# Attention decay exponents built in row and column groups of TensorE, a new instruction order, and waits written bank first

## The chip, the core and the metric

One core of one Trainium2 chip runs the whole program. The metric is the device time of one execution in microseconds: 2255.4 us, the median of three runs of the kernel before (2251.21 to 2259.74). The profile is of one execution that took 2251.96 us; its span from the first instruction to the last is 2249.8 us.

## The reference, cut to what matters

The input is 16 batches of 256 tokens by 128 channels, and four residual layers follow each other: a state-space attention with 32 heads (`attn_a`), a transformer block with 8 experts (`ffn`), a gated shift mixer (`attn_b`), and the same transformer block again. The change is inside the first layer:

```python
gc = jnp.cumsum(g, axis=1).transpose(0, 2, 1)
diff = jnp.where(causal, gc[:, :, :, None] - gc[:, :, None, :], -jnp.inf)
decay = jnp.exp(diff)
lam_ts = jnp.take_along_axis(lam.transpose(0, 2, 1, 3), lvl[None, None], axis=3)
att = qk * decay * lam_ts
y = jnp.einsum('bhts,bshp->bthp', att, v) + D_res
```

`lvl` is a fixed 256x256 table that names, for each pair of tokens, one of nine levels by nested halves. So log(decay * lam * dt) is, per head, a sum of something that depends on t and the level, and something that depends on s. The kernel forms this exponent for all (s, t, head) by matrix products with tables of 0, 1 and -1e30, and takes its exponential.

## The kernel before, in words

Work on a batch is cut into 303 named steps ("hops"), such as `weigh.3` or `tail1.2` (`tail` of the second transformer block, step 2). The string `PERIOD` lists all of them once, each with a lag: `up1.2+5` in turn i works on batch i-5. Five or six batches are thus in work at a time, and a turn of the list is passed once per batch. Every engine walks the same list and issues its own part of each hop, in that order; semaphores link the engines. PSUM has 8 banks: before, the steps of layer one take banks 0 to 3 (named psA) in turn, the others banks 4 to 7 (psB) in turn (`banks_of`). A bank's semaphore `filled` counts what TensorE wrote, `drained` what was read out again.

The steps that matter here:

- `gates` 0 to 6: per-token gates. In step 6 VectorE splits the part of the exponent that depends on s into three bf16 pieces (`s_parts`, L1181 to L1189), and GpSimd splits the levels' part into three (`c_parts`, L1443 to L1449), which go through DRAM (`lvl`: 38 loads on SyncE's queue) into the rows of `low` and `high`.
- `place`: TensorE turns `s_parts` (L618, two transposes), and VectorE copies them into `high_sel` (L1196 to L1198).
- `weigh.k`: k = 0 to 3 is the first block of 128 tokens t (tt = 0) for 8 heads each, k = 4 to 7 the second (tt = 1), which has a tile s for the earlier block too. Each half tile of 64 t by 8 heads fills one bank: one product over 117 rows and 512 columns (L670), and, where s and t are in one block, two over 125 rows and 256 columns (L674). That is 24 instructions of L670 and 32 of L674 per batch.
- `wexp` (ScalarE, L987) takes the exponential out of the bank, `prod` (VectorE, L1237) multiplies with `qk`, `own` (GpSimd, L1516) forms the diagonal term, `sum` (TensorE, L687 transposes of `own`, L694 products with X, two column groups of 64) adds up, `gated` (VectorE, L1245) reads that out.
- Elsewhere: `smax` (L760) works with 32-row operands in the four row groups of the array, `ep` (L798) with 9 columns in the four column groups; `tail` steps 1 and 2 (L815/L816 and L822/L823) have a copy by ScalarE between them (L1038); `gates.2` is L599.

A matmul of fp32 stands in the trace as two records. An instruction's waits: TensorE's weight load carries one of them, and the others stand ahead of it as a semaphore instruction, which the views don't list.

Of the kernel before, what the change touches and what calls it, by code (L numbers as in the profile page):

```python
# [73 lines left out]
def high_row(t, node):  # L74
    return OFF_HIGH + 3 * (NHI * t + node)


def shape_constants():
    c = {}
    c["ident"] = np.eye(P, dtype=np.float32)  # L80
    c["tri"] = np.triu(np.ones((P, P), np.float32))
    low = np.zeros((P, NQ, P), np.float32)
    for q in range(NQ):
        for r in range(QT):
            low[OFF_MASK + r, q, q * QT + r:] = NEG
        for k in range(LOW):
            for j in range(QT >> (k + 1)):
                s0 = q * QT + (j << (k + 1))
                for part in range(3):
                    low[OFF_NODE + part * NODES + node_row(k, j), q, s0:s0 + (1 << k)] = 1.0  # L90
    c["low_sel"] = low.reshape(P, NQ * P)
    hi = np.zeros((P, NT + 1, P), np.float32)
    for t in range(NT):
        for part in range(3):
            for node, (s0, s1) in enumerate(((0, QT), (2 * QT, 3 * QT), (0, 2 * QT))):
                hi[high_row(t, node) + part, t, s0:s1] = 1.0
            hi[OFF_TOP + part, NT, :] = 1.0
    c["high_sel"] = hi.reshape(P, (NT + 1) * P)
    ind = np.zeros((P, H), np.float32)
    for r in range(3 * H):  # L100
        ind[r, r % H] = 1.0
    c["head_ind"] = ind
# [1466 lines left out]
```

## Time and profile before

| | |
|---|---|
| median of 3 runs | 2255.4 us |
| profiled execution | 2251.96 us, span 2249.8 us |
| TensorE (PE) busy | 2033.1 us, 90% of the span |
| weight loads (PEld) | 1544.7 us, 69% |
| VectorE (DVE) | 1781.8 us, 79% |
| ScalarE (ACT) | 1519.9 us, 68% |
| GpSimd (POOL) | 922.2 us, 41% |
| granted TensorE clock, mean | 0.967 of full speed |

Busy matmul time is a union of modelled intervals; what a group of matmuls really takes is read from one start to the next start in the timeline. The row "[1.70 <-ACT attnT L1038]" says that the engine idled 1.70 us before this instruction and that ScalarE's write of attnT ended it; "<-issue" means that no releaser is seen on the instruction itself. Between the fill of the pipeline and its drain the kernel repeats one turn.

### The profile page before, as it was taken

The page shows a single profiled execution, that of the slowest core. Times are in us where ns is not written, and L with a number is a line of the kernel's source. Part 1 is how long each engine was busy: PE and PEld are TensorE (multiplying, and loading weights), DVE is VectorE, ACT ScalarE, POOL GpSimd, SP SyncE. Part 2 cuts the span into 40 slices and gives each one's busy share as a digit, 9 for nine tenths or more (in the row PEclk, how much of TensorE's full clock was granted, in tenths as well). Part 3 has the DMA queues.
Part 4 walks back from the last instruction along what each step waited for, and adds up shares of the span by engine and source line. Part 5 has one row for each costly group of instructions (what it writes and reads, how often), then busy time and mean ns, then how long its engine had stood idle before and what let it go on. Part 6 is the DMA issues. An engine that isn't in the chain of part 4 may idle for free.

```text
span 2249.8 us, 48192 instructions
## 1 busy us (share of the span) xinstructions
PE 2033.1 (90%) x16832; PEld 1544.7 (69%) x16832; DVE 1781.8 (79%) x4431; ACT 1519.9 (68%) x3173; POOL 922.2 (41%) x1203
## 2 busy tenths in 40 slices
PE   4879889999999999999999999999999999987756
PEld 2657667676767777676777777686777777664544
DVE  7767888988888888988888888988898888754533
ACT  3556667778686867768686867868685867744323
POOL 5212353626254453625254453625354453523231
PEclk9889999999999999999999999999999999998778
DMA  5020121120212122120212222120212222121010
GB/s 157 14 51 9 50 53 51 45 55 18 60 38 54 53 53 54 45 56 15 57 41 54 53 54 54 37 54 25 52 47 54 51 53 52 35 57 46 5 45 6
DMA packets 202207, 104.85 MB, mean 47 GB/s; under 512 B 126488, under 2 KB 188064, under 8 KB 196800
## 3 DMA queue, kind: packets, MB, share of 16 engines
q1 hardware_dynamic: 201968, 101.78, 19.6%
q8 instruction: 136, 2.23, 0.4%
q14 instruction: 103, 0.84, 0.1%
HBM read 67.90 MB, written 33.55 MB: 45 GB/s over the span
## 4 chain that ended last, share of the span: by engine, by line
PE 64%; DVE 10%; issue 4%; ACT 4%; POOL 2%; DMA 1%; SPq 0%; DVEq 0%; POOLq 0%; ACTq 0%
PE psB L869 10%; PE psB L857 9%; PE psA L694 6%; PE psA L719 5%; PE psB L798 5%; PE psA L629 5%; PE psA L670 3%; DVE nmax L1285 3%; PE psB L783 2%; PE psA L687 2%; PE psA L674 2%; PE psB L784 2%; PE psB L760 2%; PE psA L652 2%; DVE work L1210 1%
## 5 line engine op out<-in xcount | busy, mean ns | idle before, releaser
L1285 DVE TENSOR_REDUCE nmax<-psB 128x2 f32<-128x512 f32 x512 | 317.2, 682 | 51.5 <-PE psB L760 48.5
L1210 DVE SCALAR_TENSOR_TENSOR work<-psA,c_conv_w,work 128x255 f32<-128x255 f32 (+2 forms) x810 | 329.2, 473 | 16.1 <-ACT work L950 15.7
L629 PE MATMUL psA<-xnT_a,c_w_in 128*128 128x256 f32 x1088 | 297.7, 406 | 19.2 <-DVE work L1210 8.8
L1421 POOL TENSOR_SCALAR var_eps<-lnmv 128x2 f32<-128x2 f32 x128 | 40.4, 316 | 632.7 <-DVE lnmv L1094 631.4
L857 PE MATMUL psB<-x1T,c_w 128*128 128x256 f32 x1024 | 282.6, 399 | 7.2 <-ACT hid L1056 5.8
L1033 ACT ACTIVATE pt<-psB 128x512 f32<-128x512 f32 x512 | 264.5, 608 | 26.6 <-PE psB L784 26.4
L869 PE MATMUL psB<-c_w,hid 128*128 128x128 f32 x2048 | 275.0, 282 | 2.1 <-ACT pt L1033 1.9
L869 PEld LDWEIGHTS psB<-c_w,hid 128*128 128x128 f32 x2048 | 258.6, 195 | 20.6 <-issue 8.7
L1056 ACT ACTIVATE hid<-psB,c_b 128x256 f32<-128x256 f32 x496 | 212.3, 485 | 85.9 <-PE psB L857 83.8
L1237 DVE TENSOR_TENSOR att<-att,QK 128x1024 f32<-128x1024 f32 x192 | 251.2, 1341 | 10.1 <-ACT att L987 9.7
L987 ACT ACTIVATE att<-psA 128x512 f32<-128x512 f32 x384 | 200.1, 608 | 76.2 <-PE psA L670 69.6
L629 PEld LDWEIGHTS psA<-xnT_a,c_w_in 128*128 128x128 f32 x1088 | 202.1, 201 | 62.7 <-DVE work L1210 15.6
L1366 DVE SCALAR_TENSOR_TENSOR ff<-psB,w_e,ff 128x128 f32<-128x128 f32 x512 | 155.7, 345 | 95.0 <-PE psB L869 92.1
L857 PEld LDWEIGHTS psB<-x1T,c_w 128*128 128x128 f32 x1024 | 180.5, 196 | 52.8 <-ACT hid L1056 16.2
L1516 POOL TENSOR_TENSOR own<-X,ccoef 128x512 f32<-128x512 f32 x128 | 159.1, 1253 | 112.6 <-PE psA L694 64.5
L694 PE MATMUL psA<-att,X 128*64 128x128 f32 x3072 | 199.9, 280 | 0.0
L694 PEld LDWEIGHTS psA<-att,X 128*64 128x64 f32 x3072 | 168.5, 139 | 22.0 <-issue 22.0
L950 ACT ACTIVATE work<-psA,conv_b,c_conv_w 128x256 f32<-128x256 f32 x270 | 138.0, 561 | 31.7 <-PE psA L629 31.2
L1500 POOL TENSOR_TENSOR O_sb<-O_sb,hid 128x256 f32<-128x256 f32 x128 | 100.3, 784 | 114.8 <-DVE hid L1391 109.0
L798 PE MATMUL psB<-pt,V 128*9 128x256 f32 x2048 | 135.8, 380 | 4.7 <-ACT pt L1033 4.6
L970 ACT ACTIVATE Z<-psA,c_b_in 128x256 f32<-128x256 f32 x256 | 111.2, 473 | 38.7 <-PE psA L629 38.4
L670 PE MATMUL psA<-high,high_sel 117*128 117x512 bf16 x384 | 126.4, 384 | 11.8 <-DVE Z L1245 9.9
(243 smaller groups left out, 4174.9 us busy)
## 6 DMA issues: line engine op xcount, KB each, us to landing
qk_scr<-qparts SPq DMA_DIRECT2D x128, 192.0 KB, 2.6
q_stack<-qk_scr SPq DMA_DIRECT2D x96, 192.0 KB
k_stack<-qk_scr SPq DMA_DIRECT2D x32, 576.0 KB
q_max<-qk_scr SPq DMA_DIRECT2D x256, 32.0 KB, 1.8
k_max<-qk_scr SPq DMA_DIRECT2D x256, 32.0 KB, 1.8
lvl_scr<-work SPq DMA_DIRECT2D x32, 192.0 KB, 7.4
low<-lvl_scr SPq DMA_DIRECT2D x256, 1.5 KB
c_w_in<-in_in_wT SPq DMA_DIRECT2D x1, 2176.0 KB, 9.7
```

Of the source, the lines that this page charges most:

```text
L629: e.matmul(t[:, 0:T], w_in[:, first + j * P:first + (j + 1) * P], xnT_a[:, :], start=True, stop=True).then_inc(filled[b], 1)
L670: m = e.matmul(bv, sel[0:R_HIGH, :], high_buf[0:R_HIGH, c:c + 64, h0:h0 + HG], start=True, stop=not diag, skip_group_check=True)
L694: m = e.matmul(t[j * HD:(j + 1) * HD, f * P:(f + 1) * P], X[:, s, fc + j * HD:fc + (j + 1) * HD], att[:, 2 * f + j, :], start=False, stop= ...
L798: m = e.matmul(t[32 * j:32 * j + AD + 1, 0:T], V9[:, kt, 4 * g + j, :], pt[:, j % 2, :], start=(kt == 0), stop=(kt == NT - 1), skip_group_ ...
L857: e.matmul(t[:, 0:T], w_1[:, k, j * P:(j + 1) * P], x1T_b[lay][:, :], start=True, stop=True).then_inc(filled[b], 1)
L869: m = e.matmul(t[:, i * P:(i + 1) * P], hb[:, j, i * P:(i + 1) * P], w_2[:, 2 * k + j, :], start=(j == 0), stop=(j == 1))
L987: e.activation(att[:, :, c:c + 64], t[:, :].rearrange("p (t h) -> p h t", h=HG), ACT.Exp).then_inc(drained[b], 1)
L1033: e.activation(pt_b[a % PTS][:, :, :].rearrange("p h q -> p (h q)"), t[:, :], ACT.Exp, scale=float(AD) ** -0.5).then_inc(drained[b], 1)
L1056: e.activation(hid_b[lay][k % 2][:, j, :], t[:, 0:T], ACT.Relu, bias=b_1[:, 2 * k + j:2 * k + j + 1]).then_inc(drained[b], 1)
L1210: m = e.scalar_tensor_tensor(out=cv[:, back:], in0=t[:, 0:T - back], scalar=conv_w[:, c, tap:tap + 1], in1=cv[:, back:], op0=ALU.mult, op1 ...
L1237: e.tensor_tensor(att[:, :, :], att[:, :, :], bc(QK[:, kq, :], 1, HG), ALU.mult).then_inc(att_done, 1)
L1285: e.tensor_reduce(nmax[:, i, p0:p0 + 2], t[:, :].rearrange("p (h k) -> p h k", k=T), AX.X, ALU.max).then_inc(drained[b], 1)
```

## The change

Three things change together.

1. The exponents. The rows of `high` are laid out in four groups of 32 partitions, one per 32 rows of the array, with the masks of later quarters as rows of their own. For tt = 0 a unit issues two products of 64 rows and 512 columns in the two halves of the array, for tt = 1 four products of 32 rows and 512 columns in its four row groups, each into a bank of its own. The products with `low` shrink to 32 stationary columns, one per quarter of the s range, and their four outputs lie at four column groups: four instructions of 256 columns per unit. To feed this, GpSimd spreads `s_parts` into `s_wide` by six copies of 128x96 at the end of `gates.6`, `place` becomes eight transposes, and VectorE reads them out by one copy of 1024 columns. The loads of `lvl` become 39.
2. A new `PERIOD`: the hops stand in another order in many places, and each names the banks it uses after an @, any of the 8.
3. In TensorE's code the line that waits for the bank moves ahead of the line that waits for the operand at 18 places (52 hops of a turn, with `place`). In `sum`, the wait for `prod` moves from ahead of the transposes to ahead of each tile's products.

```diff
 PERIOD = """
-prod0.2+2 own0.1+2 gated0.0+2 gates0.2+1 sum0.1+2 down1.2+5 fn1.1+4 ocopy0.0+3 ep0.0+3 own0.2+2 acc1.2+5 q1.0+4
...
+xt0.5+1@4 fn1.0+3 prod0.2+1 up1.3+4@03 relu1.3+4 own0.1+1 gated0.0+1 gates0.2+0@57 down1.2+4@1 own0.2+1 exps0.0+2
+acc1.2+4 es0.0+2@3627 sum0.1+1@4 fn1.1+3@0 prod0.3+1 sum0.2+1@5 gates0.3+0 own0.3+1 weigh0.4+1@2716 gated0.1+1
...
                 elif what == "place":
...
-                    e.wait_ge(s_ready, n + 1)
-                    if u:
-                        e.wait_ge(drained[b], u)
+                    if u:
+                        e.wait_ge(drained[b], u)
+                    e.wait_ge(s_spread, n + 1)
                     for i in range(NT):
-                        m = e.transpose(tb[0:3 * H, i * P:(i + 1) * P], s_parts[:, i, :, :].rearrange("p a h -> p (a h)"),
-                                        ident_bf[:, :])
+                        for hg in range(H // HG):
+                            c = (i * (H // HG) + hg) * P
+                            m = e.transpose(tb[:, c:c + P], s_wide[:, i, hg, :, :].rearrange("p g r -> p (g r)"), ident_bf[:, :])
...
-                    for s in range(tt + 1):
-                        diag = s == tt
-                        sel = high_sel[tt if diag else 2]
-                        for half in range(2):
...
-                            m = e.matmul(bv, sel[0:R_HIGH, :], high_buf[0:R_HIGH, c:c + 64, h0:h0 + HG],
-                                         start=True, stop=not diag, skip_group_check=True)
-                            if diag:
-                                for q in (2 * half, 2 * half + 1):
-                                    m = e.matmul(bv[:, q * QT - c:(q + 1) * QT - c, :], low_sel[0:R_LOW, q, :],
...
+                    for half, row in ((0, 64), (1, 0)) if tt == 0 else ((0, 0), (0, 32), (1, 64), (1, 96)):
...
+                        rows = slice(row, row + (32 if tt else 64))
+                        if u:
+                            e.wait_ge(drained[b], u)
+                        m = e.matmul(bv, placed[rows, tt, hg, :], high_buf[rows, :, h0:h0 + HG],
+                                     start=True, stop=off, skip_group_check=True)
...
+                    for q in range(NQ):
+                        bv, b = bvs[q // 2]
+                        m = e.matmul(bv[q * QT:(q + 1) * QT, (q % 2) * QT:(q % 2 + 1) * QT, :], low_sel[0:R_LOW, :],
+                                     low_buf[0:R_LOW, tt * P + q * QT:tt * P + (q + 1) * QT, h0:h0 + HG],
...
                 elif what == "sum":
...
-                    e.wait_ge(att_done, 12 * n + tile_index(0, tt, hg, tt) + 1)
...
                     for s in range(tt + 1):
                         att = att_b[tile_index(n, tt, hg, s) % ATTS]
+                        e.wait_ge(att_done, 12 * n + tile_index(0, tt, hg, s) + 1)
...
                 elif what == "tail" and k == 2:
                     t, b, u = bank(hop)
+                    if u:
+                        e.wait_ge(drained[b], u)
                     e.wait_ge(*empty(("tail", lay, n, 1)))
-                    if u:
-                        e.wait_ge(drained[b], u)
...
                 elif what == "place":
...
-                    e.tensor_copy(high_sel[0][0:3 * H, :], tb[0:3 * H, 0:P]).then_inc(*own.step())
-                    e.tensor_copy(high_sel[1][0:3 * H, :], tb[0:3 * H, P:T]).then_inc(*own.step())
-                    e.tensor_copy(high_sel[2][0:3 * H, :], tb[0:3 * H, 0:P]).then_inc(drained[b], 1)
+                    e.tensor_copy(placed[:, :, :, :].rearrange("p i k s -> p (i k s)"), tb[:, :]).then_inc(drained[b], 1)
...
                 elif what == "gates" and k == 6:
...
+                    e.wait_ge(s_ready, n + 1)
+                    for i, g, src in ((1, 0, 0), (1, 1, 1), (1, 2, 0), (1, 3, 1), (0, 0, 0), (0, 2, 0)):
+                        m = e.tensor_copy(s_wide[:, i, :, g, 0:SROWS].rearrange("p k (a h) -> p k a h", h=HG),
+                                          s_parts[:, src, :, :].rearrange("p a (k h) -> p k a h", h=HG))
+                        m.then_inc(*((s_spread, 1) if (i, g) == (0, 2) else own.step()))
```

How the instructions stand. First TensorE at a unit of the second block of tokens, before (two transposes of `tail0.1` and a `sum` follow):

```order
L808 MATMUL psB<-c_ident,O_sb 128x128 [waits drained5,drained4]
L808 MATMUL psB<-c_ident,O_sb 128x128 x3
L808 MATMUL psB<-c_ident,O_sb 128x128 [waits drained6]
L808 MATMUL psB<-c_ident,O_sb 128x128 x3
L670 MATMUL psA<-high,high_sel 128x512 [waits drained0]
L670 MATMUL psA<-high,high_sel 128x512 [waits drained1]
L670 MATMUL psA<-high,high_sel 128x512 [waits drained2]
L674 MATMUL psA<-low,low_sel 128x256 x2
L670 MATMUL psA<-high,high_sel 128x512 [waits drained3]
L674 MATMUL psA<-low,low_sel 128x256 x2
L815 MATMUL psB<-c_ident,ff 128x128 [waits drained7,drained6]
L816 MATMUL psB<-c_ident,ff 128x128
```

And the same engine there in the changed kernel (`weigh` is L657 and L665, `tail0.1` L807/L808, `v` L738, `tail0.2` L814; drained0 to drained7 are the banks' semaphores, psB0 being bank 4):

```order
L686 MATMUL psA<-att,X 64x128 [waits att_done]
L686 MATMUL psA<-att,X 64x128 x7
L807 MATMUL psB<-c_ident,ff 128x128 [waits drained3,drained7]
L808 MATMUL psB<-c_ident,ff 128x128
L657 MATMUL psA<-high,placed 128x512 [waits drained1]
L657 MATMUL psB<-high,placed 128x512 [waits drained6]
L657 MATMUL psB<-high,placed 128x512 [waits drained4]
L657 MATMUL psA<-high,placed 128x512 [waits drained3]
L665 MATMUL psB<-low,low_sel 32x256 x2
L665 MATMUL psA<-low,low_sel 32x256 x2
L738 MATMUL psA<-c_Wv,srcT 128x128 [waits drained0]
L739 MATMUL psA<-c_Wv,srcT 128x128
```

L674 gave way to four short instructions of 32 output partitions, all four of L657 come first, and `v` and `tail0.2` follow closely on the unit.

Second, TensorE at `tail1.1` and `tail1.2`, before (L629 is `zgate`, L815/L816 is `tail1.1`, L822/L823 `tail1.2`):

```order
L629 MATMUL psA<-xnT_a,c_w_in 128x256 [waits drained3]
L815 MATMUL psB<-c_ident,ff 128x128 [waits drained6,drained5]
L816 MATMUL psB<-c_ident,ff 128x128
L822 MATMUL psB<-c_Wo,attnT 128x128 [waits drained7,drained6]
L823 MATMUL psB<-c_Wo,attnT 128x128
L629 MATMUL psA<-xnT_a,c_w_in 128x256 [waits drained0]
L629 MATMUL psA<-xnT_a,c_w_in 128x256 [waits drained1]
```

And in the changed kernel, where L617 is `zgate` and L626/L630 are `qk`:

```order
L617 MATMUL psA<-xnT_a,c_w_in 128x256 [waits drained3]
L617 MATMUL psB<-xnT_a,c_w_in 128x256 [waits drained6]
L807 MATMUL psB<-c_ident,ff 128x128 [waits drained0,drained5]
L808 MATMUL psB<-c_ident,ff 128x128
L617 MATMUL psB<-xnT_a,c_w_in 128x256 [waits drained7]
L617 MATMUL psB<-xnT_a,c_w_in 128x256 [waits drained4]
L626 MATMUL psA<-work 128x128 [waits silu_done,drained1]
L626 MATMUL psA<-work 128x128 x2
L630 MATMUL psA<-ones_f,bc_prod 128x1 [waits bc_product]
L630 MATMUL psA<-ones_f,bc_prod 128x1
L814 MATMUL psB<-c_Wo,attnT 128x128 [waits drained5,drained4]
L815 MATMUL psB<-c_Wo,attnT 128x128
```

`zgate` and `qk` now stand between the two `tail` steps. The semaphores in brackets have changed places too: before, the bank's own (drained7 for psB3 here) is named first and the operand's last; now it is the other way round.

Third, GpSimd at the end of `gates.6`, before:

```order
L1443 CAST work<-work 128x2x256 [waits cl_ready]
L1445 TENSOR_TENSOR work<-work 128x2x256 [waits pool_step]
L1447 CAST work<-work 128x2x256 [waits pool_step]
L1449 TENSOR_TENSOR work<-work 128x2x256 [waits pool_step]
L1516 TENSOR_TENSOR own<-X,ccoef 128x512 [waits filled2]
L1516 TENSOR_TENSOR own<-X,ccoef 128x512 [waits filled3]
```

And in the changed kernel (L1433 to L1439 are the split of the levels, L1446 the spread, L1515 `own`):

```order
L1433 CAST work<-work 128x2x256 [waits cl_ready]
L1435 TENSOR_TENSOR work<-work 128x2x256 [waits pool_step]
L1437 CAST work<-work 128x2x256 [waits pool_step]
L1439 TENSOR_TENSOR work<-work 128x2x256 [waits pool_step]
L1446 COPY s_wide<-s_parts 128x4x24 [waits s_ready,filled1]
L1446 COPY s_wide<-s_parts 128x4x24 x5
L1515 TENSOR_TENSOR own<-X,ccoef 128x512 [waits filled4]
L1515 TENSOR_TENSOR own<-X,ccoef 128x512 [waits filled2]
```

The six copies stand between the split and `own.6`, and the first of them waits for VectorE's `s_ready`.

## Rows read from the trace of the kernel before

**Rows 1.** Chain of waits: its shares by line, then its steps (start us, us, engine, line)
```profile
by line: PE psB L869 10.2%; PE psB L857 8.9%; PE psA L694 6.4%; PE psA L719 4.7%; PE psB L798 4.6%; PE psA L629 4.6%; issue 4.4%; PE psA L670 2.8%; DVE nmax L1285 2.6%; PE psB L783 2.3%; PE psA L687 2.2%; PE psA L674 1.9%; PE psB L784 1.8%;
...
327.81 3.77 PE psA L719 x32
...
1974.67 3.77 PE psA L719 x32
```

**Rows 2.** Windows: us, busy of PE, PEld, DVE, ACT, POOL, then clock, DMA; the sum's turn is 960.00:1086.72
```profile
1067.71:1074.05 6.34, 5.98 (x68) 4.04 (x66) 6.27 (x7) 4.02 (x10) 6.12 (x6) 1.00 0.69 175
1074.05:1080.38 6.33, 6.33 (x69) 5.58 (x68) 6.26 (x12) 1.98 (x5) 3.99 (x3) 1.00 0.18 50
...
sum 126.72, PE 121.32 PEld 93.23 DVE 110.07 ACT 94.68 POOL 57.57; mean PE 6.07 PEld 4.66 DVE 5.50 ACT 4.73 POOL 2.88
```

**Rows 3.** Timeline of PE, weighing units of token blocks 0 and 1: start us, busy us
```profile
1040.56 0.38 PE L670 MATMUL psA<-high,high_sel 117*128 117x512 bf16 x1
1040.78 0.38 PE L674 MATMUL psA<-low,low_sel 125*128 125x256 bf16 x2
...
1041.44 0.60 PE L652 MATMUL psA<-c_ident,work 128*128 128x128 f32 x4
...
1079.43 0.81 PE L670 MATMUL psA<-high,high_sel 117*128 117x512 bf16 x3
...
1080.74 0.27 PE L815 MATMUL psB<-c_ident,ff 128*128 128x128 f32 x1
...
1080.96 0.60 PE L687 MATMUL psA<-c_ident,own 128*128 128x128 f32 x4
```

**Rows 4.** Timeline of PE around the row maxima (L760) and attention times V (L798)
```profile
1004.75 1.05 PE L798 MATMUL psB<-pt,V 128*9 128x256 f32 x16
1005.74 1.13 PE L857 MATMUL psB<-x1T,c_w 128*128 128x256 f32 x4
...
1009.80 1.89 PE L629 MATMUL psA<-xnT_a,c_w_in 128*128 128x256 f32 x8
...
1011.53 0.27 PE L815 MATMUL psB<-c_ident,ff 128*128 128x128 f32 x1
...
1014.15 1.03 PE L629 MATMUL psA<-xnT_a,c_w_in 128*128 128x256 f32 x4
1015.11 0.40 PE L760 MATMUL psB<-k_max,q_max 32*128 32x256 bf16 x8
1015.44 2.00 PE L629 MATMUL psA<-xnT_a,c_w_in 128*128 128x256 f32 x8
```

**Rows 5.** Timeline of PE and DVE, the step place
```profile
1031.09 0.28 PE L618 MATMUL psA<-ident_bf,s_parts 128*96 128x128 bf16 x2 [0.28 <-DVE work L1210]
1031.21 1.08 PE L888 MATMUL psB<-srcT,c_w_mix 128*128 128x256 f32 x4
...
1032.22 0.21 DVE L1196 COPY high_sel<-psA 96x128 bf16<-96x128 bf16 x1
1032.36 0.21 DVE L1197 COPY high_sel<-psA 96x128 bf16<-96x128 bf16 x1
```

**Rows 6.** Timeline of ACT, POOL and PE around L822 and L687, with their idle time
```profile
1013.16 0.39 ACT L1038 ACTIVATE attnT<-psB 128x256 f32<-128x256 f32 x1
...
1013.60 0.49 PE L822 MATMUL psB<-c_Wo,attnT 128*128 128x128 f32 x2 [1.70 <-ACT attnT L1038]
...
1048.66 1.04 POOL L1516 TENSOR_TENSOR own<-X,ccoef 128x512 f32<-128x512 f32 x1
...
1049.81 0.63 PE L687 MATMUL psA<-c_ident,own 128*128 128x128 f32 x4 [0.97 <-issue]
```

**Rows 7.** Timeline of POOL and DVE at the end of the step gates
```profile
1075.22 1.04 POOL L1516 TENSOR_TENSOR own<-X,ccoef 128x512 f32<-128x512 f32 x1
...
1075.34 1.00 DVE L1189 TENSOR_TENSOR s_parts<-work,s_parts 128x64 bf16<-128x64 f32 x1
```

**Rows 8.** One line of POOL: duration ns min/median/max, first and last start, forms
```profile
L1472 POOL CAST qparts<-qkf x64: 396/396/1273, 135.4 to 2169.2; 128x256 bf16<-128x256 f32 x64
```

More of the change, by code:

```diff
@@ L81, in shape_constants @@
     c["tri"] = np.triu(np.ones((P, P), np.float32))
[L82 to L102, printed above, removed]
+    low = np.zeros((P, QT), np.float32)
+    for r in range(QT):
+        low[OFF_MASK + r, r:] = NEG
+    for k in range(LOW):
+        for j in range(QT >> (k + 1)):
+            s0 = j << (k + 1)
+            for part in range(3):
+                low[OFF_NODE + part * NODES + node_row(k, j), s0:s0 + (1 << k)] = 1.0
+    c["low_sel"] = low
+    place = np.zeros((P, 2, 4, ROWG), np.float32)
+    rows = np.zeros((4, ROWG, 2, H), np.float32)
+    for g in range(4):
+        for r in range(SROWS):
+            rows[g, r, :, r % HG::HG] = 1.0
+    for g, r, _, t0, _, span in HIGH:
+        s0, s1 = span or (0, P)
+        place[s0:s1, t0 // P, g, r:r + 3] = 1.0
+    for g, r, t, q in MASKS:
+        place[(q + 1) * QT:, t, g, r] = NEG
+        rows[g, r, q % 2, :] = 1.0
+    c["place"] = place.reshape(P, 2 * P)
+    c["high_rows"] = rows.reshape(P, 2 * H)
     before = np.zeros((P, NE, NE), np.float32)
@@ L153, in hop_words, with hop_banks @@
         name, rest = word.split(".")
-        step, n = rest.split("+")
+        step, n = rest.split("@")[0].split("+")
         yield name[:-1], int(name[-1]), int(step), int(n)
+def hop_banks(text):
+    for word in text.split():
+        name, rest = word.split(".")
+        if "@" in rest:
+            yield (name[:-1], int(name[-1]), int(rest.split("+")[0])), tuple(int(b) for b in rest.split("@")[1])
 def order():
@@ new lines, in _ @@
+                    for half, row in ((0, 64), (1, 0)) if tt == 0 else ((0, 0), (0, 32), (1, 64), (1, 96)):
+                        off = row in (0, 64) and tt == 1
+                        t, b, u = bank(hop, half if off or tt == 0 else 2 + half)
+                        bv = t[:, :].rearrange("p (t h) -> p t h", h=HG)
+                        rows = slice(row, row + (32 if tt else 64))
[3 more added lines that the diff above has]
+                                     start=True, stop=off, skip_group_check=True)
+                        if off:
+                            m.then_inc(filled[b], 1)
+                        else:
+                            bvs.append((bv, b))
@@ L1425, in _ @@
                     if hop == ("gates", 0, 0, 0):
[L1426 removed]
                         e.wait_ge(gates_loaded, 16 * len(gates_consts))
[L1428 to L1429 removed]
+                        for q in range(2):
+                            e.tensor_copy(high_buf[:, q * QT:(q + 1) * QT, :], bc(high_rows[:, q, :], 1, QT)).then_inc(*own.step())
                 elif what == "gates" and k == 5 and n == 0:
```

192 lines of the change are left out of this document (85 added, 107 removed).

## The prediction

> **What bounds the kernel now.** I read the chain of waits first. Its share by line names TensorE in nearly every place, and it repeats: the first 32-record step of L719 in a turn starts at 327.81 us and, 13 turns later, at 1974.67 [rows 1]. A turn is (1974.67 - 327.81) / 13 = 126.7 us. The reader should see that the 13 equal turns are 1647 us of a span of 2249.8, with 328 us of filling ahead and 275 us of draining behind, and that a saving has to be made per turn. Then the windows, which cut one turn into 20 stretches: in their sum TensorE is busy 121.3 of 126.7 us, VectorE 110.1, ScalarE 94.7, GpSimd 57.6 [rows 2]. So TensorE is the bound, with 5.4 us of idle time and some more in gaps that the modelled ends hide, and VectorE follows 11 us behind it. In two stretches of 6.3 us, where the units of the second token block run, VectorE is busy 6.27 and 6.26 us [rows 2]: there it is as tight as TensorE. Last the timeline, start to start, for the price of one unit.
>
> **The change part by part.**
>
> *The products.* A unit of the first block takes 1041.44 - 1040.56 = 0.88 us from its start to the next instruction's, one of the second 1080.74 - 1079.43 = 1.31 us [rows 3]. Four of each: 8.76 us per turn. One product of 512 columns takes 1040.78 - 1040.56 = 0.22 us, so one of 256 columns 0.11. The new unit costs 0.22 + 0.11 = 0.33 us if its instructions in different groups of the array really run together, whichever block it is. Two steps of this kernel do that already. L760, eight products of 256 columns in four row groups, takes 1015.44 - 1015.11 = 0.33 us, where one after the other they would take 8 x 0.11 = 0.88 [rows 4]. L798, 16 records in four column groups, takes 1005.74 - 1004.75 = 0.99 us, where a full-array fp32 record of 256 columns takes (1011.53 - 1009.80) / 8 = 0.216, so 3.46 us serially [rows 4]. L760 is two rounds of four at 0.11, L798 four rounds of four at 0.216, and both take about 0.11 us more than their rounds. So 8 units become 8 x 0.33 = 2.64 us.
>
> *The change of grouping.* That 0.11 us is a price. Ahead of L760, four records of L629 take 1015.11 - 1014.15 = 0.96 us instead of 4 x 0.216 = 0.865 [rows 4]: 0.095 us go each time the array passes from one grouping to another. Counted down the order of one turn, there are 52 such passages before and 66 after, since a unit now goes from rows to columns and often out again: 14 x 0.095 = +1.33 us.
>
> *place.* Two transposes take 1031.21 - 1031.09 = 0.12 us [rows 5]; eight take 0.48: +0.36 us on TensorE. VectorE's three copies of 128 columns start 0.14 us apart [rows 5]; one of 1024 columns takes 8 x 0.14 = 1.1 us instead of about 0.5: +0.6 us, between 0 (if it takes no longer than the three) and +1.2. It stands between the taps, where VectorE has the slack of the turn's other stretches; without that cover it would add its 0.6.
>
> TensorE's own sum is -8.76 + 2.64 + 1.33 + 0.36 = -4.4 us per turn.
>
> *What else the order moves.* Two idle stretches go. L822 waited 1.70 us for ScalarE's copy of attnT [rows 6]; now `zgate` and `qk` stand in that gap. ScalarE reads `zgate` ahead of the copy, so I leave 0.4 us: -1.3. L687 after L599 waited 0.97 us [rows 6]; now a `down` stands there: -1.0. `tail0.2` however now follows `tail0.1` by a unit and `v` only, while ScalarE has four exponentials ahead of the copy: +0 to +1.5 us, I take +0.7. Other hops moved in the same way and I can't see their waits; -1 to +2 us, taken as +0.7.
>
> *The waits.* The code says bank first, operand last. The order's rows name the bank first before, and the operand first after, so the wait that stands on the weight load is now the bank's, and the operand's stands alone ahead of it. The trace shows both kinds. L822 carried its operand: the copy ends at 1013.16 + 0.39 = 1013.55, the product starts at 1013.60, 0.05 us later. L687's `own` stood alone (so its idle time says "issue"): the end at 1048.66 + 1.04 = 1049.70, the product at 1049.81, 0.11 later [rows 6]. At most 52 x 0.06 = 3.1 us per turn if every operand were late, 0 if none is; the rows show a handful of late ones, +0.3. The wait that `sum` moves behind its transposes can only help where `prod` is late; 0 to -0.5, taken as 0.
>
> *The spread.* Six GpSimd copies of 96 columns. The nearest row is 0.40 us for 256 columns at best, 1.27 at worst [rows 8]: 2.4 to 7.6 us. Queued behind them is `own.6`, and `sum.6` waits for that. `s_ready` comes at 1075.34 + 1.00 = 1076.34, `own.6` started at 1075.22 and takes 1.04 [rows 7], so it would end between 1079.8 and 1085.0, where `sum.6` began at 1080.96 [rows 3]: 0 to 4 us late, the low end being nearer to rows of that size. The 39th load where there were 38 I cost at nothing: in the order SyncE issues the last of them behind `q0.1`, far ahead of `weigh.0`; without that cover `weigh.0` would wait for it.
>
> Net of the last three parts: -1.3 - 1.0 + 0.7 + 0.7 + 0.3 = -0.6 us per turn.
>
> *The sum.* The products are on the chain for 2.8% + 1.9% = 4.7% of the span [rows 1], 106 us, of the 16 x 8.76 = 140 that they take: three quarters. A saving in them shows by between three quarters and all of it, since what is not on the chain today lies close to it; I take nine tenths: 16 x 4.4 x 0.9 = 63 us. The idle time counts in the 13 turns: 8 us. From the profiled execution's 2251.96 us, 71 less is 2181; the median of the runs stands 3.4 us higher, so 2184 us.
>
> What the Trainium skill says on this agrees in kind and differs in size: "TensorE: Matmul & The Clock Gate", section "Measured speedup vs the span model", has 3.07 times for four row tiles of 512 columns, and not 4. By that figure the four products of a second-block unit would take 4 x 0.22 / 3.07 = 0.29 us (an estimate from that page) instead of 0.22, and the result would be 16 x 4 x 0.07 = 4 us higher. L760's row, once its passage of 0.095 is taken off, is nearer to full overlap.
>
> **The rivals.**
>
> 1. *The readers set the pace.* In the stretch of the second block VectorE is full (6.27 and 6.26 of 6.3 us) while TensorE has gaps [rows 2], so what TensorE saves there, 4 x (1.31 - 0.33 - 0.19) = 3.2 of the 4.4 us, only becomes waiting for `prod` and `gated`. Against it: over the whole turn VectorE has 16 us of slack, and the new order puts `v`, `tail0.2` and `down` among the units. Left are 1.2 + 0.6 = 1.8 us per turn, 16 x 1.8 = 29: 2226 us. The Trainium skill's page "TensorEngine Tiling (Array Packing)", section "PSUM Bottleneck", states this as a rule: tiling speeds up TensorE but not the read-out of PSUM, which may become the limit. Whether it holds is seen in VectorE's share of the turn.
> 2. *The change doesn't do what it says, and GpSimd is late.* The waits are the wrong way round in the order's rows, and `own.6` is queued behind the spread. If the copies took 1.27 us each and every operand were late, 4 + 1 us (a third of the 3.1) would cancel the 5.0 saved: 2255 us, no change. Against it: GpSimd is busy for 57.6 of 126.7 us, and the copies are small.
> 3. *The groups don't run together here* (slower). Unlike L760 the unit feeds 64 rows or writes 32 columns from 125 rows, each to banks of its own. If the products ran one after another, they would cost what they do now, 8.76 us in all (the columns are the same), and the 14 passages and `place` come on top: +1.7 us per turn, 15 x 1.7 = 25: 2280 us. It decides from the point where the eight units take over 8.76 - 1.69 = 7.1 us instead of 2.64, under 1.25 instructions at a time. L760 and L798 speak against it.
>
> **How the numbers follow.** The forecast 0.62, its own range 2154 to 2202 (16 x 4.4 = 70 us and the 8, and 13 x 1.8 = 23 for one more idle stretch like L822's gone; or three quarters of the 70 and nothing else). Rival 1 0.22, rival 2 0.08, rival 3 0.08. No change means within 0.5%, 2244 to 2267 us, about what three runs of this kernel can tell. Faster: 0.62 + 0.22 = 0.84; same 0.08; slower 0.08. The range of 8 in 10 leaves out rivals 2 and 3 and a little at either end: 2146 to 2238 us.
>
> **What would show it.** In the changed profile a unit's products should start within 0.02 us of each other, and 0.5 to 0.6 us should pass from its first to the next step; the turn should be about 122 us, with TensorE near 117 and VectorE near 111 of it. Rival 1 shows as a turn of about 125 us with longer waits of TensorE for `prod` or `gated`; rival 2 as waits of L678 for `own.6` and many short "issue" gaps; rival 3 as starts 0.2 us apart within a unit. The prediction is wrong if the turn doesn't shorten by at least 2 us, or if it shortens by over 8, which would mean that the order's gain was the larger part.

## The result, and the profile after

The changed kernel takes 2225.95 us (median of 4 runs, 2222.42 to 2229.10) against 2256.93 us before (4 runs, 2251.21 to 2259.74) in the same comparison: a ratio of 0.9865, 95% interval 0.9839 to 0.9892. It is faster by 1.35%, with an interval clear of 1: by 31 us, where I forecast 71. The profiled execution took 2223.85 us, its span is 2222.1.

The first view is the windows, for two neighbouring turns of after (us, then busy time of TensorE, its weight loads, VectorE, ScalarE and GpSimd with their counts, the granted clock, DMA share, GB/s). They answer to [rows 2].

```profile
820.74:946.51 125.77, 119.44 (x1063) 90.88 (x1059) 112.05 (x273) 94.24 (x199) 58.37 (x80) 1.00 0.23 48
946.51:1073.88 127.37, 121.08 (x1063) 92.34 (x1059) 112.73 (x274) 94.25 (x199) 58.36 (x80) 0.99 0.21 47
```

A turn is 125.77 us, not 122, and some turns are 127.37. TensorE's sum is 119.4 us where I had about 117, and VectorE's rose by 2 us (110.1 before). Cut as in [rows 1], the span gives: start of the fourth turn 452.5 before and 441.9 after, the next twelve turns 1522.1 and 1511.7, the rest 275.2 and 268.5. Filling and draining brought 10.6 + 6.7 = 17 us; the twelve turns brought 10.4, where the forecast had 12 x (63 / 16 + 8 / 13) = 55. Filling and draining gave about what the forecast left for them, 71 - 55 = 16 us; what went wrong is in the turn.

The timeline of TensorE shows one unit of the second block in after (start us, busy us); it answers to [rows 3].

```profile
1056.32 0.39 PE L657 MATMUL psA<-high,placed 32*128 32x512 bf16 x2
1056.33 0.39 PE L657 MATMUL psB<-high,placed 32*128 32x512 bf16 x1
1056.33 0.38 PE L657 MATMUL psA<-high,placed 32*128 32x512 bf16 x1
1056.65 0.29 PE L665 MATMUL psA<-low,low_sel 125*32 125x256 bf16 x4
1056.87 0.33 PE L800 MATMUL psB<-c_ident,O_sb 128*128 128x128 f32 x1
```

The four groups start within 0.01 us, and 0.55 us pass to the next step, of the 0.5 to 0.6 expected. The products work as forecast. Adding, over one turn without a low clock in each kernel (from 1086.67 us before, from 694.99 after), what passes from each step's start to the next one's, the two product lines went from 9.17 to 4.68 us, the waits at L822 and L599 of [rows 6] from 2.30 and 2.20 to 0.56 and 1.08. Against that `place` went from 0.12 to 0.90, the row maxima (L752) from 3.72 to 6.07, the sums of attention times X (L686) from 11.70 to 12.44. All other lines together rose by some 2.4 us. The turn lost 0.96. The waits of TensorE in after (engine, line, what ended the wait: us in total over the execution, times, longest) name the new ones; the two rows behind them are the same waits before:

```profile
PE psB L752 <- DVE x L1302: 15.2, 12, 1.3
PE psB L752 <- DVE nmax L1276: 15.1, 27, 1.8
...
PE psB L807 <- DVE ff L1294: 12.7, 17, 1.5
```

```profile
PE psB L760 <- DVE nmax L1285: 8.8, 22, 2.5
...
PE psB L815 <- DVE ff L1303: 4.1, 4, 1.4
```

All three wait for VectorE. L752 (the row maxima's products) waits for banks that VectorE hasn't emptied, of a residual sum (`x`) or of earlier row maxima (`nmax`), and L807 (`tail0.1`) for its operand `ff`. VectorE is late there: in the turn from 946.51 us it has no idle time of over 0.25 us between 1046 and 1072 us, and `prod` takes longer. The page's groups of `prod` (x192 | busy us, mean ns | idle before), before and then after:

```profile
L1237 DVE TENSOR_TENSOR att<-att,QK 128x1024 f32<-128x1024 f32 x192 | 251.2, 1341 | 10.1 <-ACT att L987 9.7
```

```profile
L1228 DVE TENSOR_TENSOR att<-att,QK 128x1024 f32<-128x1024 f32 x192 | 283.2, 1502 | 6.0 <-ACT att L980 4.7
```

The same instruction became 0.16 us longer on average. Where, the timeline of GpSimd and VectorE shows, ahead of the last units of the turn:

```profile
1059.66 1.31 POOL L1446 COPY s_wide<-s_parts 128x96 bf16<-128x96 bf16 x6 [0.44 <-DVE s_parts L1184]
1060.93 3.03 POOL L1515 TENSOR_TENSOR own<-X,ccoef 128x512 f32<-128x512 f32 x2
```

```profile
1060.90 4.13 DVE L1228 TENSOR_TENSOR att<-att,QK 128x1024 f32<-128x1024 f32 x2
...
1065.36 2.34 DVE L1228 TENSOR_TENSOR att<-att,QK 128x1024 f32<-128x1024 f32 x2
```

The pair of `prod` beside the two `own` takes 4.13 us, the next pair, with GpSimd idle, 2.34. The spread stands ahead of `own.6` in GpSimd's queue and has pushed `own.6` and `own.7` exactly onto the ninth and tenth `prod`.

Last, the ends of both turns (windows of 2.5 us, columns as above):

```profile
815.74:818.24 2.50, 0.99 (x11) 0.53 (x11) 2.50 (x8) 0.00 (x0) 0.00 (x0) 1.00 0.99 84
818.24:820.74 2.50, 2.50 (x45) 1.95 (x42) 2.50 (x5) 0.00 (x0) 0.00 (x0) 1.00 1.09 100
1066.38:1068.88 2.50, 1.23 (x17) 0.69 (x13) 2.50 (x7) 0.00 (x0) 0.00 (x0) 1.00 0.91 194
1068.88:1071.38 2.50, 2.26 (x21) 1.71 (x21) 2.50 (x5) 0.00 (x0) 0.00 (x0) 0.64 1.09 82
1071.38:1073.88 2.50, 2.50 (x35) 2.12 (x31) 1.49 (x4) 0.00 (x0) 0.00 (x0) 0.68 0.74 84
```

In each of the 11 turns TensorE is idle for over half of one such stretch, while VectorE is full. In 4 of them the granted clock then falls from its upper level to its lower one (1.00 is 2.4 GHz, 0.50 is 1.2) for a part of the next two stretches, whose means are 0.64 and 0.68, and that turn is 1.6 us longer. No turn of before from the fourth on shows that.

### The profile page after: what moved, and what is told of

The parts are those of the page before. It is cut to its first block and busy times, and to the rows that moved or that the text cites. A ratio compares the mean times of both kernels' runs of the same rounds, so it can differ in the third digit from the quotient of the medians.

```text
span 2222.1 us, 48483 instructions
## 1 busy us (share of the span) xinstructions
PE 1985.2 (89%) x16928; PEld 1492.8 (67%) x16928; DVE 1801.5 (81%) x4399; ACT 1512.9 (68%) x3171; POOL 947.8 (43%) x1299
## 5 line engine op out<-in xcount | busy, mean ns | idle before, releaser
L1515 POOL TENSOR_TENSOR own<-X,ccoef 128x512 f32<-128x512 f32 x128 | 165.7, 1310 | 92.6 <-DVE ccoef L1220 32.5
L1201 DVE SCALAR_TENSOR_TENSOR work<-psA,c_conv_w,work 128x255 f32<-128x255 f32 (+2 forms) x405 | 181.7, 475 | 15.8 <-ACT work L943 15.6
L617 PE MATMUL psB<-xnT_a,c_w_in 128*128 128x256 f32 x576 | 177.0, 410 | 14.3 <-DVE work L1201 4.3
L1201 DVE SCALAR_TENSOR_TENSOR work<-psB,c_conv_w,work 128x255 f32<-128x255 f32 (+2 forms) x405 | 179.4, 474 | 1.1 <-ACT work L943 0.7
L1026 ACT ACTIVATE pt<-psA 128x512 f32<-128x512 f32 x288 | 162.5, 610 | 10.9 <-PE psA L776 10.8
L617 PE MATMUL psA<-xnT_a,c_w_in 128*128 128x256 f32 x512 | 155.7, 403 | 14.6 <-DVE hid L1201 7.8
L861 PE MATMUL psA<-c_w,hid 128*128 128x128 f32 x1152 | 161.6, 284 | 5.2 <-DVE nmax L1276 4.6
L988 ACT ACTIVATE att<-Z 128x1024 f32<-128x1024 f32 x64 | 62.4, 1046 | 151.0 <-DVE Z L1236 151.0
L861 PEld LDWEIGHTS psA<-c_w,hid 128*128 128x128 f32 x1152 | 147.3, 195 | 23.6 <-DVE nmax L1276 7.0
L849 PE MATMUL psA<-x1T,c_w 128*128 128x256 f32 x512 | 154.0, 393 | 0.2 <-ACT Z L963 0.2
L1276 DVE TENSOR_REDUCE nmax<-psA 128x2 f32<-128x512 f32 x208 | 136.9, 677 | 19.3 <-PE psA L752 19.3
L1026 ACT ACTIVATE pt<-psB 128x512 f32<-128x512 f32 x224 | 133.2, 619 | 8.5 <-PE psB L776 8.4
L617 PEld LDWEIGHTS psB<-xnT_a,c_w_in 128*128 128x128 f32 x576 | 102.3, 195 | 51.0 <-ACT Z L963 11.2
```

Source lines behind the costliest of these rows:

```text
L617: e.matmul(t[:, 0:T], w_in[:, first + j * P:first + (j + 1) * P], xnT_a[:, :], start=True, stop=True).then_inc(filled[b], 1)
L849: e.matmul(t[:, 0:T], w_1[:, k, j * P:(j + 1) * P], x1T_b[lay][:, :], start=True, stop=True).then_inc(filled[b], 1)
L861: m = e.matmul(t[:, i * P:(i + 1) * P], hb[:, j, i * P:(i + 1) * P], w_2[:, 2 * k + j, :], start=(j == 0), stop=(j == 1))
L1026: e.activation(pt_b[a % PTS][:, :, :].rearrange("p h q -> p (h q)"), t[:, :], ACT.Exp, scale=float(AD) ** -0.5).then_inc(drained[b], 1)
L1201: m = e.scalar_tensor_tensor(out=cv[:, back:], in0=t[:, 0:T - back], scalar=conv_w[:, c, tap:tap + 1], in1=cv[:, back:], op0=ALU.mult, op1 ...
L1276: e.tensor_reduce(nmax[:, i, p0:p0 + 2], t[:, :].rearrange("p (h k) -> p h k", k=T), AX.X, ALU.max).then_inc(drained[b], 1)
```

## The experiments

All ratios are to the kernel before, timed on the same chip in the same comparison. The runs lie on different chips, so one kernel is compared with another by its ratio, not by its us. "Turn" is the median of those of the fourth to the fourteenth turn of the profiled execution that have no low clock, "low" how many of these 11 have one, `prod` the twelve of a turn together, on the mean of the 11 turns, in us.

| kernel | us | ratio, 95% | turn | low | prod |
|---|---|---|---|---|---|
| before | 2256.93 | 1 | 126.72 | 0 | 16.0 |
| after | 2225.95 | 0.9865 (0.9839-0.9892) | 125.77 | 4 | 18.5 |
| n_old_order | 2230.79 | 0.9906 (0.9884-0.9929) | 125.44 | 1 | 16.4 |
| o_new_order | 2208.88 | 0.9801 (0.9778-0.9825) | 125.57 | 0 | 16.9 |
| a_small_own | 2175.37 | 0.9662 (0.9637-0.9687) | 122.21 | 5 | 15.5 |
| b_small_own | 2226.76 | 0.9885 (0.9865-0.9906) | 125.98 | 0 | 15.7 |
| a_waits_back | 2220.53 | 0.9875 (0.9857-0.9893) | 125.75 | 3 | 18.5 |
| a_double | 2221.27 | 0.9872 (0.9853-0.9891) | 125.73 | 4 | 18.5 |
| a_spread_late | 2217.45 | 0.9854 (0.9833-0.9874) | 125.06 | 8 | 16.9 |
| a_own_timed | 2191.92 | 0.9742 (0.9728-0.9757) | 123.42 | 3 | 16.0 |
| a_prod_half | 2171.38 | 0.9638 (0.9618-0.9659) | 121.61 | 8 | 10.3 |
| o_prod_half | 2190.82 | 0.9726 (0.9707-0.9745) | 124.67 | 0 | 8.7 |
| o_own_timed | 2210.64 | 0.9816 (0.9796-0.9836) | 125.53 | 0 | 15.4 |
| a_own_split | 2198.24 | 0.9763 (0.9742-0.9784) | 123.63 | 4 | 17.1 |
| a_fill | 2188.66 | 0.9718 (0.9704-0.9732) | 123.39 | 0 | 15.9 |

**The two halves of the change apart.** Theory A, from the traces: VectorE, held up by GpSimd, sets the turn. n_old_order puts the old PERIOD and the old bank rule into the changed kernel; o_new_order puts the new PERIOD with its banks into the kernel before.

```diff
 (n_old_order, against after)
-PERIOD = """ weigh0.6+2@2610 gated0.4+2 ...
+PERIOD = """ silu0.8+2 place0.0+2 mix1.9+4 ...
-        for j, b in enumerate(banks.get(...)):
+        ring, n = banks_of(*hop)
```

> The new products, place, spread and waits in the old order of steps and with the old banks. Theory A (VectorE, held up by GpSimd's `own` next to `prod` in the new order, and full in the second-block stretch, sets the pace there): the products are worth something by themselves, since in the old order `own` and `prod` meet less; TensorE's 3.5 us per turn come through by a third to a half, 2225 to 2240 us, and `prod` keeps a mean of about 1.34 us. Rival B (the gain is the new order's, the products save nothing): 2250 to 2265 us. Rival C (the products are the gain and the new order costs what is missing): 2190 to 2210 us.

> The old products, place and waits in the new order of steps with its banks. Theory A: TensorE has some 3.5 us more per turn than in the changed kernel, but 2 to 3 us of it go into the waits that it has there for VectorE; `prod` mean near 1.5 us; 2240 to 2260 us. Rival B: 2225 to 2235 us, as the changed kernel. Rival C: 2265 to 2285 us, slower than before.

Measured: 0.9906 and 0.9801. The products (with `place`, the spread and the waits) alone save 0.9%, inside theory A's range; the order alone saves 2.0%, both together 1.35%: in the new order the new products cost 0.6% instead of saving anything, and none of the three cases fits o_new_order. Its turn without the products is 125.57 us, with them 125.77; most of the 0.6% is in the filling and in the low clock, not in this difference. At the place shown above, GpSimd and VectorE of o_new_order read:

```profile
1547.50 1.05 POOL L1497 TENSOR_TENSOR own<-X,ccoef 128x512 f32<-128x512 f32 x1
1550.79 1.34 POOL L1497 TENSOR_TENSOR own<-X,ccoef 128x512 f32<-128x512 f32 x1 [2.24 <-PE psA L675]
```

```profile
1550.01 3.21 DVE L1218 TENSOR_TENSOR att<-att,QK 128x1024 f32<-128x1024 f32 x2
```

Without a spread `own.6` is done ahead of the pair, which takes 3.21 instead of 4.13 us.

**GpSimd's `own` cut, after and before.**

```diff
-  own_b[k % 2] ... [all 64 channels of a head]
+  w = HD if n == 0 and k < 2 else 8
+  own_b[k % 2] ... [:, :, 0:w]
```

(The tile is 64 columns then; where the width is HD the whole tile of 512 is made.)

> The changed kernel with GpSimd's `own` on 64 instead of 512 columns from the second turn on (it leaves out seven eighths of the product X times ccoef; the buffers keep older numbers). Theory A: `prod` falls from a mean of 1.50 us to about 1.3, the units of the second block to 1.21 each; TensorE's wait of 1.3 us for VectorE between the last two `sum` steps goes, and with it the stretches at a lower clock; the turn falls by 1.5 to 3 us, 2180 to 2200 us. Rival D (VectorE's load is not what TensorE waits for; an interlock elsewhere sets the turn): less than 5 us, 2220 to 2226.

> The kernel before with the same cut of `own` (seven eighths of X times ccoef left out from the second turn on). Theory A: here only two of the twelve `prod` of a turn run beside `own` for long, so the cut is worth much less than in the changed kernel: `prod` from 1.34 to about 1.27 us, 0 to 10 us in all, 2245 to 2257. Rival D: the same as in the changed kernel, whatever that is.

Measured: 0.9662 and 0.9885, 2.0 points off the changed kernel's ratio and 1.2 off before's. The turn of after falls by 3.6 us, that of before by 0.7. The first agrees with theory A and was a little more than expected; before's 25 us were expected as 10 at most, of which the turns hold 0.85 x 11 (their means with all turns are 126.92 and 126.07) and the filling 12. Theory A had before's `prod` fall and it hardly did (16.0 to 15.7 us per turn), so before's gain isn't explained by it. The cut also shortens GpSimd, for whose `own` a `sum` waits in before [rows 6]; no run shows what that is worth. The low clock of after didn't go, it moved: now in 5 turns, after another stretch.

**The waits, TensorE's work and the spread's place.**

```diff
 (a_waits_back, 19 places)
-  if u: e.wait_ge(drained[b], u)
   e.wait_ge(xn_ready, n + 1)
+  if u: e.wait_ge(drained[b], u)
 (a_double)
+  for _ in range(2):
       m = e.matmul(bv, placed[rows, tt, hg, :], high_buf[rows, :, h0:h0 + HG], ...)
 (a_spread_late: the six copies as a hop of their own)
-  ... prod0.7+2 own0.7+2 ...
+  ... prod0.7+2 own0.7+2 spread0.0+1 ...
```

> The changed kernel with the order of the two waits as before at all those places; nothing is left out. By the prediction's own price (0.06 us for each late operand, a handful of them per turn) 0 to 0.3 us per turn: 2220 to 2227 us. Rival F (the waits are what separates the changed kernel from the old products in the new order): 2205 to 2214 us.

> The changed kernel with each product of the high rows issued twice, so that TensorE has some 2 to 3 us more work per turn; nothing is left out. Theory A: that time is there as waiting anyway, 2215 to 2235 us, at most 0.6 us per turn. Rival C (TensorE sets the turn, as I forecast): 2 to 3 us per turn, 2256 to 2270 us.

> The changed kernel with the six copies of the spread moved on GpSimd from ahead of `own.6` to behind `own.7`; nothing is left out. Theory A (VectorE sets the pace where the second block's units run, and the spread pushes `own.6` and `own.7` onto the ninth and tenth `prod`): `own.6` starts about 1.7 us earlier in the turn, the ninth `prod` falls from 2.15 to about 1.2 us, TensorE's wait of 1.3 us behind it shrinks and the stretches at a lower clock with it; the mean turn goes from 125.9 to about 125 us, 2205 to 2216 us. Rival E (the spread's place is of no account, and the old products do better in the new order for the way TensorE's own steps fall): within 5 us of the changed kernel, 2221 to 2231.

The waits: 0.9875 against 0.9865, no difference that can be told, and the same turn. Doubling: 0.9872. A turn of it, to be read beside after's 125.77 with 119.44 of TensorE:

```profile
691.12:816.87 125.75, 120.83 (x1087) 91.42 (x1083) 111.35 (x272) 94.33 (x199) 58.32 (x80) 1.00 0.21 47
```

TensorE has more work (1.8 us from start to start) and the turn is the same: its time there is free, rival C is out. The late spread gives 0.9854, by the ratio within 5 us of the changed kernel as rival E had it (its 2217.45 us lie between the two ranges), but not by E's way: the ninth and tenth `prod` fell from 2.15 and 2.06 to 1.25 and 1.28 us and the turn without a low clock to 125.06, as theory A said; then 8 turns instead of 4 have the low clock and take 126.3. So the spread's place costs VectorE 1.7 us per turn. Over the 11 turns 0.7 x 11 = 8 us came of putting it elsewhere, and the clock took back half: its low turns cost 8 x 1.26 = 10 us here and 4 x 1.58 = 6 us in the changed kernel.

**`own` kept off `prod`.**

```diff
-  ... ep0.0+2@3 q1.0+3@0 ocopy0.0+2 up1.4+4@72 own0.4+1 ...
+  ... ep0.0+2@3 own0.4+1 q1.0+3@0 ocopy0.0+2 up1.4+4@72 ...
-  ... prod0.5+1 gates0.6+0 weigh0.5+1@1745 own0.6+1 ...
+  ... prod0.5+1 own0.6+1 gates0.6+0 weigh0.5+1@1745 ...
+  if k == NU - 1: e.wait_ge(att_done, 12 * n + 12)
```

> The changed kernel with GpSimd's `own` kept away from `prod`: `own.4` goes ahead of the first query split, `own.6` ahead of the split of the levels, and `own.7` waits for the turn's last `prod`; nothing is left out. Theory A: the ninth and tenth `prod` fall from 2.15 and 2.06 to 1.2 us, the fifth from 1.59 to 1.2; VectorE gains some 2 us per turn in the stretch where it is full, and the turn falls by 1 to 2.5 us: 2185 to 2212 us. Rival D (an interlock elsewhere): 2220 to 2230 us, or slower if `own.7` comes too late for `sum.7`.

Measured: 0.9742, 1.2% better than the changed kernel, whose work it does in full. The last two pairs of `prod` and GpSimd beside them:

```profile
676.42 2.47 DVE L1228 TENSOR_TENSOR att<-att,QK 128x1024 f32<-128x1024 f32 x2
679.22 2.43 DVE L1228 TENSOR_TENSOR att<-att,QK 128x1024 f32<-128x1024 f32 x2
```

```profile
676.15 3.29 POOL L1446 COPY s_wide<-s_parts 128x96 bf16<-128x96 bf16 x6
681.79 1.04 POOL L1517 TENSOR_TENSOR own<-X,ccoef 128x512 f32<-128x512 f32 x1 [2.36 <-DVE att L1228]
```

The pair that took 4.13 us takes 2.47; now the copies wait (3.29 instead of 1.31 us), which nobody needs soon. The fifth `prod` fell from 1.59 to 1.50 us only, not to 1.2; the sixth instead, from 2.06 to 1.21.

**What are the products worth when VectorE has room?**

```diff
-  e.tensor_tensor(att[:, :, :], att[:, :, :], bc(QK[:, kq, :], 1, HG), ALU.mult)
+  e.tensor_tensor(att[:, 0:HG // 2, :], att[:, 0:HG // 2, :], bc(QK[:, kq, :], 1, HG // 2), ALU.mult)
```

> The changed kernel with `prod` on half of its columns (half of each tile of weights is left unmultiplied). Theory A (VectorE is what the turn waits for): VectorE has some 6 to 9 us less per turn, and the turn falls until TensorE bounds it, 119 to 122 us, 2120 to 2175 us. Rival D: the turn is tied elsewhere and stays above 124 us, 2195 us or more.

> The old products in the new order, with `prod` on half of its columns (half of each tile of weights is left unmultiplied). Theory A: with VectorE relieved, TensorE bounds both this and the changed kernel with the same cut, and the products are worth then what I forecast for them: 2.5 to 4 us per turn, so this is 35 to 60 us above that run. Rival G (the new products save next to nothing even where TensorE is the bound): within 15 us of it.

> The old products in the new order, with GpSimd's `own` moved in the three ways of the earlier run; nothing is left out. Theory A: VectorE gains less here (the ninth `prod` ran alone already), TensorE's longer products show a little: 2196 to 2210 us, against 2192 with the new products. Rival G: 2180 to 2192 us, the new products being of no use even then.

Measured: 0.9638 and 0.9726 with half of `prod`, 0.9816 with `own` moved under the old products. One turn each of a_prod_half and o_prod_half:

```profile
1408.10:1529.70 121.60, 118.26 (x1062) 90.95 (x1058) 103.18 (x274) 94.18 (x199) 53.18 (x80) 1.00 0.22 50
```

```profile
1424.90:1549.24 124.34, 121.36 (x1056) 94.09 (x1052) 100.93 (x276) 94.45 (x199) 50.52 (x74) 1.00 0.23 50
```

The same row of o_new_order, for its VectorE:

```profile
1435.09:1560.47 125.38, 121.91 (x1057) 94.03 (x1053) 110.75 (x275) 94.63 (x199) 55.65 (x74) 1.00 0.21 47
```

With VectorE relieved by 9 to 10 us the changed kernel's turn falls by 4.2 us, the old products' by 0.9 only. Between the two the products are worth 124.67 - 121.61 = 3.1 us per turn, as expected; the times differ by 0.88%, 20 us instead of 35 to 60, since 8 of 11 turns of the first have the low clock (1.65 us each) and the fillings are alike. Moving `own` does nothing under the old products (a turn of 125.53 after 125.57; the 2210.64 us lie just above theory A's range) and makes 2.4 us under the new ones, so with `own` moved the products are worth 125.53 - 123.42 = 2.1 us per turn. That settles what bounds what: with the old products TensorE holds the new order's turn at 125.5; with the new ones VectorE holds it at 125.8.

**One step further, and the clock.** a_own_split adds one wait to a_own_timed; a_fill repeats one product there.

```diff
 (a_own_split, GpSimd, gates.6)
+  e.wait_ge(s_ready, n + 1)
 (a_fill, TensorE, weigh)
+  for _ in range(4 if k in (0, 2) and row == 64 else 1):
       m = e.matmul(bv, placed[rows, tt, hg, :], ...)
```

> The changed kernel with the three moves of `own` and one more: GpSimd's split of the levels waits until VectorE has made its own three parts (`s_ready`), so that VectorE's two casts there take 0.2 us each instead of 1.18; nothing is left out. Theory A (whatever GpSimd does beside VectorE's two-operand work in this stretch is paid by the turn): VectorE 1 to 2 us sooner at the ninth `prod`, which the split may take back in part where it then runs beside `prod`; 2180 to 2192 us. Rival H (the levels' way through memory comes too late for `weigh.0`): slower than 2195 us.

> The kernel with `own` moved, and the first high product of units 0 and 2 issued four times instead of once (1.3 us more work for TensorE per turn, in the stretch where it waits for banks and after which its clock falls in some turns); nothing is left out. Theory K (the idle time that the shorter products leave is what lets the clock fall, and the clock then takes 1.1 us in each such turn): no more turns at a lower clock, all steady turns between 123.3 and 124.3 us, 2185 to 2195 us in spite of the added work. Rival L (the clock falls for another reason; the added work is just added): the low clock stays in a third of the turns and the time is 5 to 15 us longer, 2197 to 2207 us.

a_own_split: 0.9763 against 0.9742, 5 us longer by the ratios and not 0 to 12 us shorter, with intervals that overlap. VectorE's two casts did fall to 0.20 us each (from 0.49 and 1.03 in a_own_timed), but the split of the levels then stands beside the ninth and tenth `prod`:

```profile
678.02 0.61 POOL L1438 CAST work<-work 128x512 bf16<-128x512 f32 x1
678.71 2.01 POOL L1440 TENSOR_TENSOR work<-work 128x512 bf16<-128x512 f32 x1
```

```profile
678.04 3.77 DVE L1228 TENSOR_TENSOR att<-att,QK 128x1024 f32<-128x1024 f32 x2
```

That pair takes 3.77 us, in a_own_timed 2.47. The twelve `prod` rose from 16.0 to 17.1 us, which is what the casts had gained. Rival H has no part in it: in the 11 turns no product of the high rows starts over 0.6 us after the instruction ahead of it, in either kernel. a_fill: 0.9718, with six products more per turn (1.3 us at 0.22 each; from one start to the next the two product lines grew by 0.75 us, since the rest falls into their waits). The windows of a_own_timed and then of a_fill, at the same place of a turn:

```profile
756.35:761.35 5.00, 4.21 (x37) 1.91 (x36) 4.77 (x10) 4.97 (x13) 2.25 (x3) 1.00 0.00 2
761.35:766.35 5.00, 4.66 (x26) 4.18 (x23) 4.06 (x11) 3.20 (x6) 1.56 (x2) 0.66 0.01 2
```

```profile
754.52:759.52 5.00, 4.68 (x37) 2.13 (x34) 4.77 (x10) 4.97 (x13) 2.27 (x3) 1.00 0.01 2
759.52:764.52 5.00, 4.66 (x45) 3.67 (x42) 4.97 (x16) 4.61 (x9) 2.01 (x4) 1.00 0.02 5
```

With the idle time filled the clock stays at its upper level in all 11 turns, and they take 123.4 to 124.0 us; theory K holds at this place of the turn. The five executions of a_fill agree: their mean granted clock is 0.964 to 0.968, that of a_own_timed's five 0.959 to 0.962. (More work alone doesn't do it: a_double, with twice the high products, has the low clock in 4 turns as the changed kernel has.) It is the fastest version that computes everything: 2188.66 us, 1.5% better than the changed kernel by the ratios; the step from a_own_timed is small, with intervals that overlap a little.

## Why the prediction was wrong, step by step

**The products, right.** 0.55 us from a second-block unit's start to the next step was expected and is there. With the passages I had 2.64 + 1.33 = 4.0 us per turn, a saving of 4.8; it is 4.68 after 9.17, a saving of 4.5.

**place, under-sized.** TensorE 0.90 instead of 0.48 us. VectorE's copy, expected at 1.1 us, takes 0.69.

**What else the order moves, half right.** The waits at L822 and L599 shrank as forecast, by 1.7 and 1.1 us. The waits that I couldn't see, taken as +0.7, are more: the row maxima alone wait 2.35 us longer.

**The waits, right.** Whichever wait rides on the weight load, it is worth nothing that can be measured here.

**The spread: the step that failed first.** I had the six copies at 2.4 to 7.6 us and `own.6` 0 to 4 us late, took 0, and asked only whether `sum.6` would wait for it. The copies take 1.31 us, less than I had; `own.6` starts 1.7 us later than it could without them, and what that costs isn't `sum.6`'s wait but VectorE: 1.7 us in the ninth and tenth `prod`. I had treated GpSimd as an engine of its own and `prod` as a fixed 1.2 us, though the trace of before had `prod` at 1191 to 2178 ns in one group. The Trainium skill has the rule, on "SBUF — State Buffer", section "SBUF: two separate sides": a VectorE operation with two SBUF inputs and a GpSimd operation that reads SBUF take a shared port pair as an exclusive lock, and the loser waits for the whole instruction. The trace agrees (4.13 against 2.34 us for a pair of `prod`), and I should have weighed it.

**The sum: the step that failed most.** "A saving in them shows by between three quarters and all of it" came from TensorE's share of the chain before. That share doesn't say how far behind the next bound lies. It lay 1 us behind: with the order's own gain TensorE's limit is already at 125.5 us per turn, and VectorE's is 125.8. So the products' net 3.7 us per turn (4.5 less 0.8 for `place`) had nothing to give, and 2.1 to 3.1 of them appear once `own` is out of the way or `prod` is halved. This is rival 1, which I gave 0.22 and 2226 us. Its signs came in part: a turn of 125.8 us and longer waits of TensorE for VectorE, though for row maxima, `x` and `ff` and not for `prod` or `gated`. My argument against it, 16 us of slack over the turn, was the error: the slack lies where the second block's units are not. That its 2226 us met the measured time is luck: it had 1.8 us in each of 16 turns, and a turn lost 1.0, or 0.6 on the mean of the 11 turns, low clock and all; the 17 us of filling and draining made up for it. The page that I cited with it, the Trainium skill's "TensorEngine Tiling (Array Packing)", section "PSUM Bottleneck", names the read-out of PSUM as what may become the limit. The trace agrees in part: TensorE waits for banks that VectorE has to read, but what makes VectorE late there is `prod`, which reads SBUF (halving it took 4.2 us off the turn). Rival 2's lateness of `own.6` was real, but its price was VectorE's; rival 3 is out by the starts 0.01 us apart.

**What no step had.** With the new products TensorE is idle in short stretches, and the clock falls after some of them: 4 x 1.6 = 6 us in the changed kernel. The three kernels with the old products in the new order show no such turn, but only a_fill tests the cause, and at another place of the turn than the changed kernel's.

Open: the filling. Its fourth turn starts at 430.6 us in o_new_order and at 438 to 442 in the changed kernel and its near copies, which is most of the 18 us between the spans of the two. The low clock appears there too, but none of the runs separates it. Open too is why the cut of `own` made the kernel before 25 us faster.

## What to carry to other kernels

Before a saving on the bound engine is counted, find where the next engine is full, stretch by stretch, and take the saving only up to that limit; doubling the saved work, as a_double did, shows in one run whether it was free. A move on GpSimd can be paid by VectorE, 1.7 us per turn here: look at which of its two-operand instructions on SBUF will stand beside it, and at the spread of durations of one form of instruction. Idle gaps on TensorE can cost more than the gap itself: where the clock fell after one, the turn was 1 to 2 us longer. Useful or even repeated work in such a gap can pay, as a_fill shows for one.

## What was unexpected in the hardware

In the changed kernel `prod` takes 1207 to 1226 ns when GpSimd is idle (39 of 192) and 1.57 us on average, 1191 to 2184 ns, when GpSimd works for over half of it; `own` ranges from 1037 to 2033 ns. VectorE's cast of 128x64 from fp32 to bf16 takes 194 to 195 ns in all 32 of a_own_split, where GpSimd waits for it, and 1027 to 1180 beside GpSimd at L1182 of the changed kernel. Instructions of VectorE that read PSUM don't show it: the row maxima took 670 to 693 ns alone and 657 to 692 beside GpSimd.

The six repeated products per turn that should lengthen a turn removed a loss of 1.1 us in three turns of 11: TensorE is then busy for 4.68 instead of 4.21 of the 5 us ahead of the place where its clock used to fall.
